# Who waits for a free place before a gather: SyncE or GpSimd

## The edit

SyncE now waits only for the arrivals and counts them. The waits for a free place move into GpSimd's own stream: each gather from the ninth on waits for its products by a number in a register, which GpSimd loads 8 at a time, once in 8 gathers, four gathers ahead of use. In g4 the gather into place 4 also waits for the turned list, whose scratch lies in places 4 to 7.

```diff
-        arrived, freed = s.sem("arrived"), s.sem("freed")
-        hot_ready, summed = s.sem("hot_ready"), s.sem("summed")
+        arrived, granted, hot_ready, summed = (s.sem(n) for n in ("arrived", "granted", "hot_ready", "summed"))
...
-                held = [sp.alloc_register(f"{s.name}_done{n}") for n in range(BT)]
-                sp.sem_inc(freed, BT - LAG)
                 for e in range(EC):
-                    n = e % BT
-                    if n == 0:
-                        done = at_least_one(sp, held, registers(nc, mybir.EngineType.SP, pairs, T_DONE, e, 1,
-                                                                TILES + 2 * BT))
-                    sp.wait_ge(gathered[n], (e // BT + 1) * 16)
+                    sp.wait_ge(gathered[e % BT], (e // BT + 1) * 16)
                     sp.sem_inc(arrived, 1)
-
-                    sp.wait_ge(summed, done[n])
-                    sp.sem_inc(freed, 1)
...
+                held = [[pool.alloc_register(f"{s.name}_done{h}{n}") for n in range(BT)] for h in range(2)]
                 for e in range(EC):
-
-                    pool.wait_ge(freed, e + 1)
+                    if e == LAG and records is not None:
+                        pool.wait_ge(records.turned, 3)
+                    if e >= BT:
+
+                        pool.wait_ge(summed, held[e // BT % 2][e % BT])
+                        pool.sem_inc(granted, 1)
                     pool.indirect_dma_start(rows[:, e % BT, :], None, table,
                                             bass.IndirectOffsetOnAxis(other[:, e, R_ROW:R_ROW + 1], 0)).then_inc(gathered[e % BT], 16)
+                    if e % BT == BT - LAG and e + LAG < EC:
+
+                        at_least_one(pool, held[(e + LAG) // BT % 2],
+                                     registers(nc, mybir.EngineType.Pool, pairs, T_DONE, e, 1, TILES + 2 * BT))
```

## The program it belongs to

```python
out = jax.ops.segment_sum(h[src] * norm[:, None], dst, num_segments=n_nodes)     # twice, 256 and 512 wide
msg = x[row] * edge_weight[:, None]
x_neigh = jax.ops.segment_sum(msg, col, num_segments=n_nodes)                    # once, 512 wide
messages = support[src] * edge_vals[:, None]
output = jax.ops.segment_sum(messages, dst, num_segments=input.shape[0])         # once, 512 wide
```

## Baseline

| what | us |
|---|---|
| time before, median of 3 runs (lowest, highest) | 4507.08 (4505.89, 4510.4) |
| the profiled execution, its own time | 4505.97 |
| its span | 4503.8 |
| TensorE matmul busy in the span | 3044.4 (68%) |
| GpSimd busy in the span | 2855.2 (63%) |

### Its profile

One profiled execution on the slowest core, in us unless ns is written; L12 is line 12 of the kernel. 1 busy time (PEld: TensorE's weight loads), 2 busy tenths in 40 slices (PEclk: granted clock), 3 DMA queues, 4 the chain that ended last, 5 costly groups with the idle time before them and its releaser, 6 DMA issues. The chain is left out here.

```text
span 4503.8 us, 53980 instructions
## 1 busy us (share of the span) xinstructions
PE 3044.4 (68%) x11557; PEld 1585.7 (35%) x11558; DVE 1771.0 (39%) x4352; ACT 917.6 (20%) x2408; POOL 2855.2 (63%) x3191
## 2 busy tenths in 40 slices
PE   7576665377777754555565777776888888477774
PEld 6344443244444333333332222232333334122321
DVE  8455554666666761222221122254222225122223
ACT  3111111266666651000020000022000004000002
POOL 5666666566666666666665666666666667566663
PEclk8777777588998887666787999988999999698998
DMA  3211110365555252333335666643666651366665
GB/s 103 76 46 64 46 62 15 103 179 161 165 163 162 71 137 81 90 92 90 89 98 175 179 181 177 181 118 85 183 181 180 179 166 60 92 183 179 184 182 159
DMA packets 220017, 576.10 MB, mean 128 GB/s; under 512 B 63334, under 2 KB 67438, under 8 KB 219436
## 3 DMA queue, kind: packets, MB, share of 16 engines
q0 software_dynamic: 170144, 465.11, 36.7%
q1 hardware_dynamic: 49714, 109.17, 7.4%
HBM read 527.32 MB, written 46.77 MB: 127 GB/s over the span
## 5 line engine op out<-in xcount | busy, mean ns | idle before, releaser
L1673 PE MATMUL g_part<-g_rows,g_hot 128*128 x3328 | 1547.8, 610 | 653.7 <-issue 343.5
L1673 PEld LDWEIGHTS g_part<-g_rows,g_hot 128*128 128x128 f32 x3328 | 674.3, 217 | 1525.5 <-issue 1491.7
L1638 DVE TENSOR_SCALAR g_hot<-k_columns,k_rec 128x128 f32<-128x128 f32 x1248 | 352.5, 363 | 924.3 <-PE g_part L1673 509.5
L1232 POOL DMA_INDIRECT at_rows<-h_table,at_index x392 | 392.5, 1001 | 253.1 <-ACTq L1258 134.4
L1294 PE MATMUL at_part<-at_rows,at_hot 128*128 x832 | 404.6, 571 | 180.6 <-DVE at_hot_first L1308 59.4
L1593 POOL DMA_INDIRECT g_rows<-x_w_neigh,k_rec x392 | 373.6, 953 | 209.8 <-issue 93.2
L1593 POOL DMA_INDIRECT g_rows<-hidden_scaled_w,k_rec x392 | 372.8, 951 | 210.8 <-issue 96.8
L1593 POOL DMA_INDIRECT g_rows<-support,rs_rec_src x392 | 372.8, 951 | 209.5 <-issue 101.9
L1593 POOL DMA_INDIRECT g_rows<-x_scaled_w,k_rec x392 | 373.8, 954 | 204.4 <-issue 119.2
L1622 ACT COPY k_acc<-g_part 128x512 f32<-128x512 f32 (+1 forms) x100 | 53.3, 533 | 2169.7 <-PE g_part L1673 1306.8
L675 POOL DMA_INDIRECT edges_by_dst<-fr_records,f_dst_slots x392 | 383.8, 979 | 167.5 <-issue 166.8
(11 more groups left out here) (419 smaller groups left out, 3515.8 us busy)
## 6 DMA issues: line engine op xcount, KB each, us to landing
f_rows<-low_rows SPq DMA_DIRECT2D x28, 896.0 KB
f_x_in<-in_x SPq DMA_DIRECT2D x25, 256.0 KB, 2.7
h_table<-f_h SPq DMA_DIRECT2D x25, 256.0 KB
gat_h_all<-h_table SPq DMA_DIRECT2D x5, 1280.0 KB
n_x<-in_x SPq DMA_DIRECT2D x25, 256.0 KB
x<-n_out SPq DMA_DIRECT2D x25, 256.0 KB
hidden_scaled_w<-k_acc SPq DMA_DIRECT2D x25, 256.0 KB
n_x<-x SPq DMA_DIRECT2D x25, 256.0 KB
```

Of the source, the lines that this page charges most:

```text
L1232: pool.indirect_dma_start(rows[:, n, 0:F], None, h_table, bass.IndirectOffsetOnAxis(index[:, h, n:n + 1], 0)).then_inc(gathered[n], 16)
L1638: dve.tensor_scalar(hot[:, j % RING, :], k.columns[:, 0:P], rec[:, j, R_LOCAL:R_LOCAL + 1], rec[:, j, R_W:R_W + 1], ALU.is_equal, ALU.mult ...
L1673: pe.matmul(part[:, bass.ds(tile[n] % BANKS, 1), 0:width].rearrange("p o f -> p (o f)"), hot[:, u % RING, :], rows[:, bass.ds(place[n], 1) ...
```

## Expected

The prediction took GpSimd's gathers to set the pace in the four sums. About 165 us saved from waits, minus about 45 us for loads, gave 120 us less: 4387 us, range 4300 to 4490 us.

## Timing with the edit

Slower: a run takes 0.78% more time than it did.

The changed kernel took 4546.28 us (median of 9 runs, 4532.64 to 4556.71) beside 4510.96 us of the kernel before (10 runs, 4502.0 to 4515.93). The ratio is 1.0078 with a 95% interval of 1.0065 to 1.0092: about 35 us slower, where 120 us less were forecast. The profiled execution has a span of 4537.1 us.

The account below looks back on a forecast made before the run.

Parts of the forecast that it names:

- the change takes the arrival out of this loop; that removes up to 222 us: In the four sums, gathers would wait only for products eight chunks back; up to 222 us removed, about 165 us expected.
- GpSimd sets the pace: In the four sums, GpSimd's gathers bound the time: about 570 us each, 1.45 us for each of 392 gathers.
- TensorE's waits for arrivals should shrink with it: In the four sums, TensorE's 188.1 us of waits for arrivals should shrink once arrivals leave the gathers' loop.
- The loads, counted at 45 us: On GpSimd in the four sums, 192 added loads cost about 45 us; 105 us if wholly between gathers.
- The other side, as it was given: Four sums: SyncE waits are TensorE's backlog, nothing gained, all loads bare: 4612 us; slower by over 0.2% had chance 0.11.

## Review

### Why the prediction was wrong

**The main cause.** The change turned the wait that a gather carried into an instruction of its own ahead of the gather in GpSimd's stream. A gather that had been held now starts 0.77 us after its wait is met, where it started 0.28 us after. The kernel before, with only this lone wait added, took 4550.72 us beside 4513.02 us (ratio 1.0089), which covers the whole measured loss (1.0078). The lone wait added 49.1 us to the four sums of the kernel before, and 42.3 us to those of a kernel in which ScalarE releases the places. The sums run in cycles of 16 products, 26 to a sum; one full 0.50 us in each would be 4 x 26 x 0.50 = 52 us. That is an estimate made after the fact: at 0.50 us for each of the 186 and 168 held gathers of the two runs it would be 93 and 84 us, so about half of the added latency shows in the time. In the kernel in which ScalarE releases, the lone wait took the third sum from 568.3 to 583.0 us, and one cycle of it from 21.77 to 22.29 us.

**The step that failed: "the change takes the arrival out of this loop; that removes up to 222 us".** The waits for SyncE's release were read as waits for late data. They were not. SyncE waited for an arrival and then for products, in one stream, and the profile names only the stream that let the gather go. In the trace of before, of 296 us by which 360 gathers were held, 209 us belong to releases where SyncE had counted the arrival and then still stood for over 0.15 us until the products were counted. In about 180 of these 209 us the trace has the product itself ended before the arrival was counted: its count came late. In the changed kernel, where GpSimd waits for the counts itself, one sees it directly: the counts of four products that ended between 3511.35 and 3513.93 us all arrived within 0.13 us, from 3514.25 us on, and ended a hold of 3.5 us. And the arrivals were late mainly because SyncE counted them late: it counted an arrival in the narrow sum 3.51 us (median) after the gather's start, 6.11 us at the 90th percentile; once it did nothing but count, in the changed kernel, 2.75 and 2.81 us. That is less than the 5.0 us of four gathers at 1.25 us. Nor did the other 87 us come back. With arrivals out of the loop and the wait still on the gather (ScalarE released the places, a median of at most 0.23 us after the product's recorded end) the kernel took 4512.81 us beside 4513.02 us. GpSimd ran ahead, found no place reported free, and then stood once for longer: 302.9 us of holds and not 296.0 us.

**"GpSimd sets the pace."** Not by itself. That all four sums take about 570 us spoke for it, since they differ in bytes and in TensorE's work. But they have the same 416 products, issued with the same waits, and a place comes free when its products are counted. What holds GpSimd is a loop: product, count, free place, gather, arrival, product. As these runs read, time that GpSimd gains between holds is given back at the next hold (the kernel in which ScalarE releases the places won nothing), and a slower end of the holds is not. No run made the gather itself faster.

**"TensorE's waits for arrivals should shrink with it."** They did, from 188.1 to 73.4 us, and it was worth nothing: TensorE's idle time without a named releaser grew by 124.5 us.

**The loads, counted at 45 us.** The term was too high. The same 192 loads in the kernel before cost about 10 us (ratio 1.0022): one takes 0.566 us, of which 10/192 = 0.05 us are seen in the time, since GpSimd's stream can run it while a gather of 0.95 us is under way (95 of the 192 in the changed kernel lie wholly within a gather and the gap behind it). The Trainium skill, in "DMA: Bandwidth & Descriptors", section "Latency and other measured facts", gives a floor of about 600 ns for a `tensor_load`. Here a load of 8 numbers together took 0.566 us on GpSimd and 0.523 us on SyncE, a little under that.

**The term that was missing.** The diff shows it: the old wait had a constant and nothing between it and the gather, the new one has a register and an increment of `granted` that nothing reads. The increment stands between the wait and the gather, and in the trace the wait is an instruction of its own. In the hold of the changed kernel that ends at 3515.05 us the next gather's wait follows 0.57 us behind, and the gather starts 0.20 us behind that second wait, 0.77 us after its own. That with the wait on the gather itself such a step would be over before the release comes is a reading; no run isolates it. The Trainium skill, in "Advanced Engine Details and Errata", section "Sequencer Loop", says that an instruction for the engine is pushed into a queue and then waits for its semaphores, while a control instruction is executed by the sequencer itself. The two latencies, 0.28 and 0.77 us, agree with that if the lone wait is such a control instruction, which the section does not say.

**The other side, as it was given** (the waits for SyncE are really TensorE's backlog, and 192 bare loads bring 4612 us), was right in its first half as far as the waits belong to TensorE, though more to its late counts than to undone products. It was wrong in its second: the loads cost about 10 us, and the lone wait was the price.

**What stays open.** The changed kernel lost less than the kernel with ScalarE's releases and the lone wait (1.0078 against 1.0122), though it has the loads as well. It waits for the products directly and saves the hop over the releasing engine; that this is the reason was not tried. Why the counts of TensorE's products arrive late and together, so that GpSimd stands once in a cycle, was not isolated either. In the hold of the changed kernel that ends at 3515.05 us, TensorE's stream has three register operations of 0.69 to 0.70 us each between 3512.06 and 3514.16 us, just ahead of the counts; in the hold of the kernel before that ends at 3494.35 us it has none, and stands in one wait of 3.05 us. The direct test of the lone wait, the register's wait on the gather itself, was not tried.

### What to carry to other kernels

Where an engine's releaser is a stream that waits for two things in turn, find out which of the two it stood at before you price the removal of one: the holds go on if the other stays. Set the time at which a count arrives beside the end of the work that it counts: a wait for products can outlast the products. Look at where a wait sits, not only at what it waits for: a constant wait on a GpSimd gather let it start 0.28 us after the release, a wait in an instruction ahead of it 0.77 us, and about half of that difference showed in the time. Before you trust a run that adds a cost by itself, see in its trace that the cost is there: loads that nothing uses were compiled away.

### What was not expected of the hardware

A register load on GpSimd (0.566 us for 8 numbers) is nearly free beside the gathers, and the gap between two gathers that need not wait is 0.30 us with the lone wait in it or without.

Four counts of TensorE's products arrived 0.04 us apart, up to 2.9 us after the recorded end of the first of them, once in a cycle of some 22 us; what holds them back is not known.

In the four sums of the kernel before, over 520 of SyncE's waits and register operations took between 0.66 and 0.74 us, where 0.017 us is the median of its waits, in clusters some 22 us apart. In the changed kernel, where SyncE waits for no products and loads nothing, none did; TensorE's instruction stream shows such steps in both (over 300 in each). In the kernel where ScalarE releases the places SyncE has none either, and it took the same time as before (4512.81 us beside 4513.02 us), so these steps on SyncE cost nothing that shows here; what makes them is not known.
